# Four-layer graph network on one core: signalling of the lookup minima, number of looked-up columns, order of the messages and interleaving

### Which function is being tuned?

```python
def gcn_conv(x, row, col, W, b, num_nodes):          # layer 0, twice
    ...
    h = x @ W
    ...
    msg = norm[:, None] * h[row]
    out = jax.ops.segment_sum(msg, col, num_segments=num_nodes)
    return out + b

def _gat_layer(x, src, dst, W, a_s, a_d, b, heads, outc):   # layer 1: 3 heads, then 1
    h = (x @ W).reshape(N, heads, outc)
    alpha_s = (h * a_s).sum(-1)
    alpha_d = (h * a_d).sum(-1)
    e = jax.nn.leaky_relu(alpha_s[src] + alpha_d[dst], SLOPE)
    m = jax.ops.segment_max(e, dst, num_segments=N)
    p = jnp.exp(e - m[dst])
    z = jax.ops.segment_sum(p, dst, num_segments=N)
    alpha = p / (z[dst] + 1e-16)
    out = jax.ops.segment_sum(h[src] * alpha[:, :, None], dst, num_segments=N)
    return out.reshape(N, heads * outc) + b

h = jnp.maximum(_layernorm(x, axis=-1), 0.0)
x = x + _L0_gnn_ref(...)      # two gcn_conv
h = jnp.maximum(_layernorm(x, axis=-1), 0.0)
x = x + _L1_gnn_ref(...)      # two _gat_layer, then h @ Wf + bf
...                           # a sheaf layer and a relational layer, untouched
```

### What was edited?

The minima of a lookup (in all three passes) raise `s_found_taken` themselves on completion, where VectorE before waited for the reduction's end and raised it with an instruction of its own; VectorE now waits for that semaphore once, before it reads the minima. `GAT1` looks up 5 columns instead of 7 (10 lookups a chunk instead of 14), so GpSimd fetches 20 instead of 18. The messages are computed with the feature as the innermost index (reads of `rows` contiguous, writes 26 elements apart) instead of the column. The lookups of the front chunk are spread over the back chunk's steps in eighths instead of sixths, with one more gap, ahead of the messages.

```diff
-LOOKED = {GCN2: 8, GAT1: 7, GAT2: 4}
+LOOKED = {GCN2: 8, GAT1: 5, GAT2: 4}
...
                 for q in range(n):
                     v.wait_ge(s_found[k], c * n + (NB * n + q + 1))
-                    then(V.tensor_reduce(rows[:, :, 1 + fetched_of(k) + q], ps_found[q % 2].rearrange("p (t f) -> p f t", f=16),
-                                         AX.X, ALU.min))
-                    v.sem_inc(s_found_taken[k], 1)
+                    V.tensor_reduce(rows[:, :, 1 + fetched_of(k) + q], ps_found[q % 2].rearrange("p (t f) -> p f t", f=16),
+                                    AX.X, ALU.min).then_inc(s_found_taken[k], 1)
                 then(V.tensor_copy(rows[:, :, 0], lanes_view(prev)[:, :, C]))
+                v.wait_ge(s_found_taken[k], c * n + (n + 2))
...
-                            then(V.tensor_reduce(part[:, m, :], src.rearrange("p j (t f) -> p f j t", f=f), AX.XY, ALU.min))
-                            v.sem_inc(s_found_taken[k], 1)
+                            V.tensor_reduce(part[:, m, :], src.rearrange("p j (t f) -> p f j t", f=f), AX.XY, ALU.min
+                                            ).then_inc(s_found_taken[k], 1)
...
-                    gaps = [n * (g + 1) // 6 for g in range(6)]
+                    gaps = [n * (g + 1) // 8 for g in range(8)]
...
                         V.tensor_copy(msg4[:, :, d, 1:LANE], eout[:, :, heads:2 * heads].rearrange("p c h -> p h c"))
+                    take_found(gaps[4])
+                    if back:
                         for h in range(heads):
-                            last = tt(msg4[:, h, 0:d, 1:LANE], rows[:, :, 0:d].rearrange("p c f -> p f c"),
-                                      bc_mid(eout[:, :, heads + h], d), ALU.mult)
+                            last = tt(msg4[:, h, 0:d, 1:LANE].rearrange("p f c -> p c f"), rows[:, :, 0:d],
+                                      bc_last(eout[:, :, heads + h], d), ALU.mult)
                         then(last)
-                    take_found(gaps[4])
+                    take_found(gaps[5])
...
-                    take_found(gaps[5])
+                    take_found(gaps[7])
                     if front:
                         into = rows_view(front[2], ROW_F[k])[:, got_n:C, 0:f]
+                        v.wait_ge(s_found_taken[k], chunk_of(front, n, n + 2))
                         then(V.tensor_reduce(into, part.rearrange("p (q u) f -> p q f u", u=units), AX.X, ALU.min))
```

### Where does the old version spend its time?

The page is one execution under the profiler, slowest core; times in us unless marked ns, Lnnn a source line. Parts: engine busy times, 40 slices in busy tenths (PEclk is TensorE's granted clock), DMA queues, the critical chain, the costliest instruction groups (busy, mean ns, idle before and its releaser), DMA issues.

```text
span 33514.7 us, 278264 instructions
## 1 busy us (share of the span) xinstructions
PE 17977.8 (54%) x84093; PEld 10667.3 (32%) x84093; DVE 18656.3 (56%) x37040; ACT 2098.0 (6%) x2818; POOL 23901.9 (71%) x22436
## 2 busy tenths in 40 slices
PE   1111189968888667777588888888872000010000
PEld 1111144433333333333366666666651000010000
DVE  4444457748888767777477777777773333311111
ACT  0000000001111100000000000000000000000000
POOL 7777777765555466665688888888886777767777
PEclk9999999979999889999677777777775555555555
DMA  1111111111111111111011111111111111100000
GB/s 50 56 52 43 34 34 40 40 25 46 46 46 46 36 37 42 42 41 40 12 12 12 12 12 12 12 12 12 12 24 39 30 29 30 28 19 13 13 13 13
DMA packets 1250129, 972.66 MB, mean 29 GB/s; under 512 B 679703, under 2 KB 1110999, under 8 KB 1244887
## 3 DMA queue, kind: packets, MB, share of 16 engines
q0 software_dynamic: 913760, 246.20, 8.1%
q1 hardware_dynamic: 203286, 415.70, 3.4%
q10 hardware_dynamic: 132192, 300.84, 2.7%
HBM read 489.14 MB, written 472.03 MB: 29 GB/s over the span
## 4 chain that ended last, share of the span: by engine, by line
POOL 53%; DVE 17%; issue 17%; PE 12%; DVEq 1%; DMA 0%; POOLq 0%; ACT 0%; SPq 0%; ACTq 0%
POOL work L582 40%; POOL acc L598 9%; PE ps L898 7%; DVE node_rows L1378 5%; DVE hn L1378 5%; PE ps L895 3%; POOL ends L640 2%; DVE ps L1068 2%; PE ps L869 1%; POOL spread L609 1%; DVE work L1345 1%; DVE scratch L1425 1%; DVE wide_lanes L1425 1%; DVE scratch L1068 1%; PE ps L862 1%
## 5 line engine op out<-in xcount | busy, mean ns | idle before, releaser
L582 POOL DMA_INDIRECT work<-table,idx_chunk x13250 | 13737.2, 1037 | 5789.4 <-issue 3972.5
L582 POOL DMA_INDIRECT work<-rel_table,idx_chunk x6250 | 5912.2, 946 | 1987.8 <-issue 1905.3
L898 PE MATMUL ps<-scratch,ends 128*128 128x512 bf16 (+2 forms) x33000 | 7325.1, 362 | 0.0
L906 PE MATMUL ps<-stage,onehot_p 128*128 128x112 f32 (+4 forms) x196 | 100.2, 615 | 7884.4 <-DVE stage L1068 7884.4
L898 PEld LDWEIGHTS ps<-scratch,ends 128*128 128x128 bf16 x33000 | 3094.6, 100 | 3449.3 <-issue 462.3
L895 PE MATMUL ps<-scratch,ends 98*128 98x512 bf16 (+2 forms) x11000 | 2984.1, 365 | 2025.1 <-DVEq L1379 1912.6
L976 PE MATMUL ps<-ends,node_rows 128*128 128x400 f32 (+1 forms) x11000 | 3917.0, 508 | 187.8 <-DVE ends L1550 187.8
L1068 DVE TENSOR_TENSOR work<-work,ps 128x200 f32<-128x200 f32 (+3 forms) x625 | 292.1, 467 | 5817.1 <-DMA work<-rel_table,idx_chunk 5788.9
L598 POOL DMA_INDIRECT acc<-add_rows,add_idx x1750 | 3090.1, 1766 | 557.1 <-issue 532.9
L1550 DVE SCALAR_TENSOR_TENSOR ends<-iota_row,scratch 128x1568 f32<-128x1568 f32 x1375 | 2523.9, 1851 | 678.6 <-PE ps L976 659.2
L976 PEld LDWEIGHTS ps<-ends,node_rows 128*128 128x128 f32 x11000 | 2093.3, 197 | 1700.8 <-DVE ends L1550 341.5
(11 more groups left out here) (286 smaller groups left out, 18248.9 us busy)
## 6 DMA issues: line engine op xcount, KB each, us to landing
work<-table,idx_chunk POOLq DMA_INDIRECT x13250, 2.4
ends<-sel ACTq DMA_DIRECT2D x375, 512.0 KB, 3.3
work<-rel_table,idx_chunk POOLq DMA_INDIRECT x6250, 2.3
running<-work SPq DMA_DIRECT2D x125, 675.0 KB, 3.1
running<-work SPq DMA_DIRECT2D x375, 200.0 KB, 2.0
sel<-scratch SPq DMA_DIRECT2D x125, 512.0 KB, 2.7
running<-work SPq DMA_DIRECT2D x125, 425.0 KB, 3.1
running<-work SPq DMA_DIRECT2D x125, 400.0 KB, 2.6
```

The lines of the kernel that those rows point to most:

```text
L582: pool.indirect_dma_start(rows[:, c, :], None, gathered[k], bass.IndirectOffsetOnAxis(ap=idx_chunk[b][:, c:c + 1], axis=0)).then_inc((s_go ...
L898: last = nc.tensor.matmul(dst, lo_T, part[:, o:o + w], start=False, stop=part is table_parts[k][2])
```

### How long did it take before?

| | before |
| --- | --- |
| time, median of 3 runs | 33489.26 us (33484.96 to 33521.85) |
| the profiled execution | 33516.55 us, span 33514.7 us |
| PE busy | 17977.8 us (54%) |
| DVE busy | 18656.3 us (56%) |
| ACT busy | 2098.0 us (6%) |
| POOL busy | 23901.9 us (71%) |
| chain that ended last, by engine | POOL 53%, DVE 17%, issue 17%, PE 12% |

### What did the forecast say?

VectorE and TensorE, waiting for each other, bound the attention passes; GpSimd's fetches become the first's new limit. Gains of 775 and 525 us, together 1300, give 32190 us, 8 times in 10 between 31920 and 32650.

### What happened to the run time?

New time over old: 0.9542, so faster.

The changed kernel takes 31965.01 us (median of 4 runs, 31927.03 to 31973.62), beside 33487.11 us for the kernel before: a ratio of 0.9542 (95% interval 0.953 to 0.9554), 1522 us less.

The account below looks back on a forecast made before the run.

Parts of the forecast that it names:

- The limit of the first pass: First attention pass: GpSimd, fetching 20 columns at 1.25 us, becomes the limit at 25.0 us a chunk; gain 775 us.
- The allowance: First attention pass: 25.7 us a chunk expected, against GpSimd's own pace of 25.0 us.
- VectorE's need of 23.4 us a chunk: First attention pass: VectorE's time after 5.5 us for four lookups, about 2 us for stops, perhaps 1 us for messages.
- The second pass: Second attention pass: from 32.2 to 28 us a chunk, 525 us gained; GpSimd's pace at least 26.3 us.
- sixteen stops of 0.2 us: Second attention pass: sixteen stops of about 0.2 us each, after VectorE's reductions, go from every chunk.
- messages that shrink and a TensorE that stalls less: Second attention pass: shorter messages and finer turns help reach 28 us a chunk; neither was given its own size.
- Perhaps 1 us: First attention pass: contiguous reads save perhaps 1 us of the messages' 2.83 us a chunk.
- The second convolution: Second graph convolution: TensorE, busy 2364.15 of 2400 us, is the limit, so signalling the minima earlier buys nothing.
- The strongest way to slower: GpSimd limits, TensorE's clock falls to half, ten lookups need about 33 us a chunk; chance of slower 0.04.
- its 33700: Whole kernel: the end time in us, given as about, if TensorE's granted clock falls to half.
- The sum: Whole kernel: 775 us from the first attention pass and 525 us from the second, together 1300 us.

### Why was the prediction right, and where its terms were off?

**The main cause.** Before the change the two attention passes went at the pace of VectorE and TensorE, which hand two PSUM halves to each other, and GpSimd waited for indices: 1108 us in the first pass, 668 in the second. The change shortens that ring until GpSimd, which takes 1.25 us a fetched column in the first convolution, where nothing else holds it, no longer waits at all. The first pass went from 4015 to 3139 us and the second from 4039 to 3332, together 1583 us; a stage between them took 57 us longer, and the kernel got 1522 us faster.

In the first pass GpSimd is now the limit. With one column fewer looked up, VectorE and TensorE had less to do, and the pass took 157 us longer, the price of 125 more fetches. In the second pass VectorE and TensorE are still the limit, by a little: the chain of work runs there over the matmuls of the lookups (55%) and their minima (24%) and not over GpSimd, and the results are gathered 56 us after the last fetch. With one column fewer looked up in this pass, the chain went over to GpSimd's fetches, and the pass took 113 us longer instead of 156. So the two paces lay 43 us apart, 0.3 us a chunk. With both passes changed in this way the kernel rose from 31965.0 to 32192.7 us.

What each part gave, from GpSimd's first fetch of the pass to the first gather of its results (the parts are added in this order; GpSimd's wait for indices beside the time):

| kernel | first pass, us | its wait | second pass, us | its wait |
| --- | --- | --- | --- | --- |
| before | 4015.2 | 1108.2 | 4038.6 | 667.7 |
| minima signal on completion | 3765.7 | 874.8 | 3689.2 | 335.0 |
| and messages in row order | 3505.1 | 618.3 | 3548.0 | 195.2 |
| and finer turns | 3432.3 | 543.9 | 3407.3 | 35.2 |
| and 5 columns looked up (the change) | 3139.0 | 0 | 3332.0 | 0 |
| 5 columns looked up, alone | 3242.1 | 28.7 | 4031.2 | 665.2 |
| the change without finer turns | 3138.9 | 0 | 3465.2 | 108.0 |

**The limit of the first pass: right.** The prediction named GpSimd's pace, 25.0 us a chunk, as the new limit, and allowed 0.7 us a chunk for not quite reaching it. The pass reached it: its fetches took 24.98 us a chunk. It expected 775 us from this pass; 876 came. The allowance is the term that was mis-sized: 0.7 x 125 = 88 us of those 101. VectorE's need of 23.4 us a chunk was the 31.9 us of the pass less the savings, waits included, and not less than the 26.0 us that VectorE was busy; it fits: VectorE was busy 19.6 us a chunk after the change and waited 3.1 us for TensorE's lookups.

**The parts of the first pass overlap.** Two columns moved alone gave 773 us, since they bring VectorE down to about GpSimd's pace. The other three parts alone gave 583 us. Together they gave 876, not the sum, because past GpSimd's pace nothing counts: without the finer turns the first pass took 3138.9 us instead of 3139.0.

**The second pass: the limit right, the gain too small.** The prediction expected 28 us a chunk, a gain of 525 us, with VectorE and TensorE still above GpSimd's 26.3 us. They are, but only just: the pass took 26.7 us a chunk, its fetches 26.2, and 707 us came. Of the 4.2 us a chunk that it expected, sixteen stops of 0.2 us are 3.2; that leaves 1.0 us, or 125 us in all, for messages that shrink and a TensorE that stalls less. These are the terms that were mis-sized. The runs give the sizes: the stop 349 us (2.8 us a chunk), the messages 141, the finer turns 141, and 75 more that came with the first pass's columns and are as large as a wait of VectorE that is told below.

**The messages: mis-sized.** "Perhaps 1 us" a chunk in the first pass was 1.3 us of VectorE's own time (three products of 1006 ns, now 571) and 2.1 us of the pass (261 us over 125 chunks). In the second pass a product of 1647 ns now takes 985. With VectorE's long steps shorter, TensorE's granted clock over the first pass went from 0.94 to 0.99 of full speed, and its busy time for the same matmuls fell by 156 us; VectorE waited 91 us less for the lookups. That the clock gave the surplus fits, but was not isolated.

The Trainium skill, page "SBUF — State Buffer" (in the section "Door 1: The DMA port swizzle"), says that accesses which jump to a new 16-byte line each time pay a penalty. The traces agree for VectorE's reads of fetched rows: 88 bytes apart, 400 elements took 435 ns more than with the 16 features of a row side by side. The same page gives PSUM lines of 8 bytes, and says that scattered access there slows matmuls. VectorE's new writes, 104 bytes apart in PSUM, show no such cost: 800 elements take 985 ns, and two-operand instructions on 800 elements from SBUF to SBUF in the kernel before took 992. The products' other factor, read from PSUM, changed its order too (in the first pass 24 bytes apart before, one value repeated after). No run separates the two, but the lookup minima read PSUM 76 bytes apart and take 1147 ns for 950 elements, 1.2 ns each as in the 985 for 800, so the rows in SBUF are the likely cause.

**The second convolution: nearly right.** The prediction gave it nothing, with TensorE busy 2364 of 2400 us. The pass's minima, first to last, went from 2748.9 to 2724.1 us, 1%; with the signalling alone it was 2724.1 us too.

**The strongest way to slower: half of it occurred, and cost nothing there.** It said that GpSimd becomes the limit, TensorE idles longer, and its clock falls to half, so that ten lookups need about 33 us a chunk (by itself that would make about 33620 us for the kernel; its 33700 are not worked out). GpSimd did become the limit of the first pass, but TensorE's granted clock over it only fell from 0.92 to 0.91 of full speed, and with 4 columns looked up to 0.83. TensorE was busy 2377 us in the changed pass, 19.0 us of a chunk's 25.0, or 1.9 us a lookup; with 7 columns looked up and the rest of the change in place, where the clock was 1.00, it was 1.7. GpSimd's pace hid the difference.

**The sum.** Forecast -1300 us, measured -1522. The parts in the profiled executions, which lie 1543 us apart: -29 us up to the first fetch of the first pass, -876, +57 in the stage between the passes, -707, +12 in what follows. Both passes gave more than forecast, 101 and 182 us, and the 57 us that the stage between took back were in nobody's sum. Without them the time would have come to about 31908 us, just under the range's lower end of 31920: that the forecast holds owes something to luck.

### What carries over to other kernels?

Before an engine is relieved, work out the pace of the engine that will be the limit next, from a stretch of the same trace in which nothing holds it: that pace bounds the gain, and parts of a change that work on the same ring do not add up beyond it. Read the limit from who waits for whom at the hand-over (here GpSimd's wait for indices), not from busy shares. That an engine has stopped waiting does not yet make it the limit: in the second pass GpSimd waits for nothing, and the chain still runs over VectorE and TensorE. So look at the chain of that stage as well, and test it by moving a little work back: the engine that is the limit makes the kernel longer by its own cost for each piece. On a path shared by VectorE and TensorE, a step of VectorE that is made shorter or cut into turns can give more than its own time (the messages gave 261 us of the first pass for 163 of VectorE's own), and a stop after a reduction less (250 us and 349, where 0.2 us for each would be 350 and 400): part of it returned as waits for TensorE, 134 us in the first pass.

### What was not expected of the hardware?

**A stage that the change does not touch got 57 us longer.** From the first gather of the first attention pass to the first fetch of the second, the kernel before took 403.6 us and the changed one 460.5. The granted clock over it was 0.58 of full speed before, and 0.50 after, the lower of the two levels (1.2 GHz) throughout. The same products of that stage, in the kernel before and then in the changed one:

```profile
L869 PE MATMUL ps<-w_heads,staged_T 48*128 48x96 f32 x196 | 25.3, 279 | 0.0
```

```profile
L869 PE MATMUL ps<-w_heads,staged_T 48*128 48x96 f32 x196 | 45.9, 425 | 0.0
```

The three groups of 196 short matmuls in that stage, of which this is one, kept TensorE busy 77.2 us before and 135.5 after: that is the difference. Ahead of them TensorE sits idle for VectorE, 139 us in both kernels and 108 of them at a stretch. The kernel with 4 and 3 columns looked up took 403.4 us there again, at 0.59; with the signalling alone it was 432.8 us at 0.54, with five columns alone 428.2 at 0.55. What tips the stage to one or the other was not tried.

**A wait of VectorE once a turn of its loop, in some kernels.** With seven columns looked up and the rest of the change in place, VectorE waits 23 times, 74.7 us, for something that the profile does not name, in the second attention pass; the changed kernel, with the same code for that pass, never does. The pass is a loop of 24 turns of five chunks, and 23 is the number of its jumps back. A queue that carries instructions moves 121 packets during the pass in the one, and 7 in the other (packets, MB, share; first with seven columns, then the changed kernel):

```profile
q14 instruction: 121, 0.99, 0.1%
```

```profile
q14 instruction: 7, 0.06, 0.0%
```

The eight kernels measured (before, after and the six of the experiments) all go the same way: an attention pass has 16 to 23 of these waits and 121 to 123 packets, or none of them and 6 or 7 packets. The kernel before has them in both passes (74.0 and 51.5 us). The signalling alone removed them from the first, so up to 74 of that pass's 250 us belong to them, and left 78.3 us in the second; the changed kernel has none. The Trainium skill, page "Runtime: NRT & Kernel Launch", section "Instruction fetch mechanics", says that a taken branch whose target is not among the two pages of code held at the time makes the engine wait for a DMA that brings it. The waits and the packets agree with that, at 3.2 us a wait (74.7 us in 23). No run moved the code alone, so what decides which loops pay stays open.
